# Exponentials over four and two banks by turns in a causal attention kernel

## The diff under test

The 136 banks of a round are cut into 46 groups instead of 68: 22 times four banks and then two, and two groups of two at the end. Two PSUM buffers are left for scores, one of four banks and one of two, used by turns; the six buffers for probabilities alternate in size in the same way. The values' matmuls no longer go by group but by units of four heads (four banks, or the two banks of paired pieces on the diagonal). TensorE's order is one group of scores, then the units whose last bank is two groups back. Groups may cross a query tile's border, units don't. Places of the early work of the feed-forward part are renumbered.

```diff
+BANKS = [(qt, items, tri) for qt, banks in score_banks() for items, tri in banks]
+SIZES = [4, 2] * 22 + [2] * 2
 def score_groups():
-    groups = []
-    for qt, banks in score_banks():
-        for i in range(0, len(banks), 2):
-            groups.append((qt, banks[i:i + 2], i == len(banks) - 2))
-    return groups
+    ends = list(itertools.accumulate(SIZES))
+    assert ends[-1] == len(BANKS)
+    return [list(range(e - n, e)) for n, e in zip(SIZES, ends)]
+
+def value_units():
+    units = []
+    for qt in reversed(range(NQT)):
+        mine = [b for b, bank in enumerate(BANKS) if bank[0] == qt]
+        cuts = [mine[0:4], mine[4:8], mine[8:10]] + [mine[b:b + 4] for b in range(10, len(mine), 4)]
+        units += [(qt, cut, n == 0, n == len(cuts) - 1) for n, cut in enumerate(cuts)]
+    return units
...
-NPB = 9
-NSB = 3
-LAG = 4
+NPB = 6
+NSB = 2
+LAG = 2
...
-        g.probs = [work(f"probs{i}", [P, 2 * QW]) for i in range(NPB)]
+        g.probs = [work(f"probs{i}", [P, max(SIZES[i % 2::2]) * QW]) for i in range(NPB)]
...
-    p_s = [g.psum[:, 2 * QW * i:2 * QW * (i + 1)] for i in range(NSB)]
+    p_s = [g.psum[:, S_BANK[0] * QW:S_BANK[1] * QW], g.psum[:, S_BANK[1] * QW:6 * QW]]
...
-            for i, (qt, banks, ends) in enumerate(GROUPS):
-                n = len(banks) * QW
+            for i, group in enumerate(GROUPS):
+                n = len(group) * QW
                 act.wait_ge(scores_ready, at(u, NGR, i + 1))
-                act.wait_ge(probs_used, at(u, NGR, i + 1))
+                wait(act, probs_used, units_of(u * NGR + i - NPB))
...
-        def body(u, first, last):
-            for i in range(0, NGR, 2):
-                for k in range(i, i + 2):
-                    if k + NSB < NGR:
-                        scores(u, k + NSB)
-                    elif not last:
-                        scores(u + 1, k + NSB - NGR)
...
-                for k in range(i, i + 2):
-                    if k >= LAG:
-                        values(u, k - LAG, last)
-                    elif not first:
-                        values(u - 1, NGR + k - LAG)
+        def in_order(cut):
+            return [(b, item) for k in range(2) for b in cut for item in BANKS[b][1][k:k + 1]]
+
+        def body(u):
+            for i in range(NGR):
+                if i + NSB < NGR:
+                    scores(u, i + NSB)
+                elif u < END:
+                    scores(u + 1, i + NSB - NGR)
...
+                for v, unit in due(u * NGR + i):
+                    values(v, unit)
+
+        def due(step):
+            return [(u, k) for u in range(NU) for k, (_, cut, _, _) in enumerate(UNITS)
+                    if u * NGR + PLACE[cut[-1]][0] + LAG == step]
```

More of the change, by code:

```diff
@@ L15 @@
+import itertools
 from contextlib import ExitStack
@@ L54 @@
 NPIECE = B * NQT
-FLAG_AT = 6
-PROJECT_AT = (12, 14, 22, 24)
-TURN_AT = (38, 48)
+FLAG_AT = 5
+PROJECT_AT = (9, 11, 15, 16)
+TURN_AT = (25, 30)
 class Shared:
@@ L148, in score_banks @@
     return out
+BANKS = [(qt, items, tri) for qt, banks in score_banks() for items, tri in banks]
+SIZES = [4, 2] * 22 + [2] * 2
 def score_groups():
-    groups = []
-    for qt, banks in score_banks():
-        assert len(banks) % 2 == 0
-        for i in range(0, len(banks), 2):
-            groups.append((qt, banks[i:i + 2], i == len(banks) - 2))
-    return groups
+    ends = list(itertools.accumulate(SIZES))
[8 more added lines that the diff above has]
+    return units
 def in_turn(banks):
@@ L171 @@
 GROUPS = score_groups()
+UNITS = value_units()
 NGR = len(GROUPS)
-NPB = 9
-NSB = 3
-LAG = 4
-assert NGR % 2 == 0
-HAS_TRI = [any(tri for _, tri in banks) for _, banks, _ in GROUPS]
+NUN = len(UNITS)
+NPB = 6
+NSB = 2
+LAG = 2
+assert NGR % 2 == 0 and NPB % 2 == 0
+S_BANK = [0, max(SIZES[0::2])]
+PLACE = {b: (i, n) for i, group in enumerate(GROUPS) for n, b in enumerate(group)}
+UNIT_OF = {b: k for k, (_, cut, _, _) in enumerate(UNITS) for b in cut}
+HAS_TRI = [any(BANKS[b][2] for b in group) for group in GROUPS]
 NMASK = sum(HAS_TRI)
 FIRST = {}
[L181 to L184, removed]
+for _b, (_qt, _items, _) in enumerate(BANKS):
+    FIRST.setdefault(_items[0][0] // KPQ, PLACE[_b][0])
+QFIRST = {qt: min(PLACE[b][0] for b, bank in enumerate(BANKS) if bank[0] == qt) for qt in range(NQT)}
+LAST = {qt: max(PLACE[b][0] for b, bank in enumerate(BANKS) if bank[0] == qt) for qt in range(NQT)}
+LAST_UNIT = {qt: max(k for k, unit in enumerate(UNITS) if unit[0] == qt) for qt in range(NQT)}
 def build(nc, x, wq, wk, wv, wo, qw, kw, cos, sin, wffn, w1s, w2s, h1s, h2s, w3s, out):
@@ L1080, in put_mask @@
             wait_apart(pool, passed, probs_ready, at(u, NGR, i + 1 + NSB))
-            mask(probs[turn_of(u, i, NPB)], [tuple(tri) for _, tri in GROUPS[i][1]]).then_inc(masked, 1)
+            mask(probs[turn_of(u, i, NPB)], [tuple(BANKS[b][2]) for b in GROUPS[i]]).then_inc(masked, 1)
         MASKS = [i for i in range(NGR) if HAS_TRI[i]]
@@ L1088, in gpsimd @@
         for i in MASKS:
-            if i > LAST[NQT - 1] and i == min(k for k in MASKS if k > LAST[NQT - 1]):
+            if i == QFIRST[NQT - 2]:
                 for k in range(4):
@@ L1096, in scalar, with units_of @@
         act.nop().then_inc(probs_ready, NSB)
+        def units_of(n):
+            return n // NGR * NUN + UNIT_OF[GROUPS[n % NGR][-1]] + 1 if n >= 0 else 0
         def body(u, first):
-            for i, (qt, banks, ends) in enumerate(GROUPS):
-                n = len(banks) * QW
+            for i, group in enumerate(GROUPS):
+                n = len(group) * QW
                 act.wait_ge(scores_ready, at(u, NGR, i + 1))
-                act.wait_ge(probs_used, at(u, NGR, i + 1))
+                wait(act, probs_used, units_of(u * NGR + i - NPB))
                 nc.scalar.activation(probs[turn_of(u, i, NPB)][:, 0:n], p_s[turn_of(u, i, NSB)][:, 0:n],
@@ L1111, in tensor @@
     def tensor(pe):
-        pe.nop().then_inc(probs_used, NPB)
         def scores(u, i):
-            qt, banks, _ = GROUPS[i]
             for piece in range(NQT):
@@ L1118, in scores @@
                     pe.wait_ge(k_in[piece], at(u, NDMA, NDMA))
-            if i == 0 or GROUPS[i - 1][0] != qt:
-                pe.wait_ge(q_in[qt], at(u, NDMA, NDMA))
+            for qt in range(NQT):
+                if i == QFIRST[qt]:
+                    pe.wait_ge(q_in[qt], at(u, NDMA, NDMA))
             pe.wait_ge(probs_ready, at(u, NGR, i + 1))
+            banks = [BANKS[b][1:] for b in GROUPS[i]]
             for n, (kb, h, q0, w, c) in in_turn(banks):
+                qt = BANKS[GROUPS[i][n]][0]
                 rows = slice((h % 2) * PARTS, (h % 2 + 1) * PARTS)
@@ L1128, in scores, with values @@
             ins.then_inc(scores_ready, 1)
-        def values(u, i, last=False):
-            qt, banks, ends = GROUPS[i]
+        def values(u, unit):
+            qt, cut, begins, _ = UNITS[unit]
             order = NQT - 1 - qt
-            if i == 0 or GROUPS[i - 1][0] != qt:
+            i = PLACE[cut[-1]][0]
+            if begins:
                 pe.wait_ge(o_copied, at(u, NQT, order + 1))
-                if last and order == 1:
+                if u == 0 and unit == 0:
+                    pe.wait_ge(prepared.lo_ready, prepared.n)
+                if u == END and order == 1:
@@ L1136, in values @@
                     pe.wait_ge(y_used, 2)
-                if last and order == 2:
+                if u == END and order == 2:
                     pe.wait_ge(xs_ready, 4)
             if qt == NQT - 1:
-                piece = min(kb for items, _ in banks for kb, *_ in items) // KPQ
+                piece = min(kb for b in cut for kb, *_ in BANKS[b][1]) // KPQ
                 pe.wait_ge(v_in[piece], at(u, 16, 16))
             pe.wait_ge(probs_ready, at(u, NGR, i + 1 + NSB))
-            if HAS_TRI[i]:
+            if any(BANKS[b][2] for b in cut):
@@ L1144, in values @@
                 pe.wait_ge(masked, at(u, NMASK, sum(HAS_TRI[:i + 1])))
[L1145 to L1150, removed]
@@ L1151, in values @@
-            ins.then_inc(probs_used, 1)
-        def body(u, first, last):
-            for i in range(0, NGR, 2):
-                for k in range(i, i + 2):
-                    if k + NSB < NGR:
-                        scores(u, k + NSB)
-                    elif not last:
-                        scores(u + 1, k + NSB - NGR)
-                if first and i == 0:
+            for b, (kb, h, q0, w, c) in in_order(cut):
+                group, n = PLACE[b]
+                ins = pe.matmul(p_o[order % 2][h * STRIP:(h + 1) * STRIP, q0:q0 + w],
+                                V[:, kb, h, :], probs[turn_of(u, group, NPB)][:, n * QW + c:n * QW + c + w],
+                                start=(kb == KPQ * qt), stop=(kb == (0 if qt else 3)),
+                                skip_group_check=True)
@@ L1161, in body @@
+            ins.then_inc(probs_used, 1)
+        def in_order(cut):
[6 more added lines that the diff above has]
```

(31 more changed lines are left out.)

## The program it belongs to

```python
attn = jnp.einsum('bhqd,bhkd->bhqk', q, k) * scale
causal = jnp.triu(jnp.full((T, T), -jnp.inf, dtype=attn.dtype), k=1)
attn = jax.nn.softmax(attn + causal[None, None, :, :], axis=-1)
out = jnp.einsum('bhqk,bhkd->bhqd', attn, v)
```

## The kernel as it stood

| what | value |
|---|---|
| median of 3 runs | 1314.7 us (1311.63 to 1314.78) |
| profiled execution, its own time | 1312.48 us |
| its span in the trace | 1310.5 us |
| TensorE, ScalarE, VectorE, GpSimd busy, whole span | 1284.2, 746.0, 758.8, 187.0 us |
| from 100 to 560 us (attention): TensorE, ScalarE busy | 456.23, 451.96 of 460 us |
| from 660 us on (feed-forward): TensorE, ScalarE busy | 639.72, 158.53 of 650 us |
| TensorE's granted clock, mean | 0.994 of full speed |

### One profiled run, no edit

How to read it: one execution, slowest core, us unless ns; L and a number is a source line. 1 busy time by engine, 2 the same in 40 slices (tenths; PEclk the granted TensorE clock), 3 DMA queues, 4 the chain that set the end, 5 groups by cost and what they waited for, 6 DMA issues and landing times.

```text
span 1310.5 us, 23246 instructions
## 1 busy us (share of the span) xinstructions
PE 1284.2 (98%) x7498; PEld 810.0 (62%) x7498; DVE 758.8 (58%) x1455; ACT 746.0 (57%) x987; POOL 187.0 (14%) x336
## 2 busy tenths in 40 slices
PE   6998999999999999999999999999999999999996
PEld 3665333333333333333788888888888888888885
DVE  6997174737373744345763846728557375483733
ACT  4677999999999999999422212212232122221311
POOL 4767030303131211122000000000000000000000
PEclk9998999999999999999999999999999999999999
DMA  5589745454354444330120100201102001020000
GB/s 189 212 265 254 234 122 127 122 127 128 114 141 123 133 121 128 92 101 5 42 57 1 51 14 2 62 0 48 16 0 64 0 32 32 0 59 5 17 1 19
DMA packets 96389, 106.81 MB, mean 82 GB/s; under 512 B 43568, under 2 KB 57776, under 8 KB 94896
## 3 DMA queue, kind: packets, MB, share of 16 engines
q1 hardware_dynamic: 96304, 105.73, 28.6%
HBM read 68.45 MB, written 33.55 MB: 78 GB/s over the span
## 4 chain that ended last, share of the span: by engine, by line
PE 89%; DVE 5%; issue 2%; SPq 2%; DMA 1%; ACT 1%; POOL 0%; DVEq 0%; ACTq 0%; POOLq 0%
PE psum L1585 49%; PE psum L1147 22%; PE psum L1124 16%; PE psum L1282 2%; DVE ra L645 1%; DVE lo L567 1%; SPq L680 1%; DMA qk_parts<-lo 1%; DVE ms L586 1%; DVE rb L647 1%; SPq L420 1%; DVE g_stats L518 1%; DMA X<-x 1%; DVE ri L592 0%; ACT probs L1103 0%
## 5 line engine op out<-in xcount | busy, mean ns | idle before, releaser
L1103 ACT ACTIVATE probs<-psum 128x1024 f32<-128x1024 f32 x544 | 499.8, 1295 | 3.6 <-PE psum L1124 3.5
L1147 PE MATMUL psum<-probs,V 128*32 128x512 f32 (+3 forms) x2560 | 304.9, 540 | 0.0
L1124 PEld LDWEIGHTS psum<-QT,KT 64*128 64x128 f32 x1280 | 108.9, 185 | 239.0 <-ACT probs L1103 194.3
L1663 ACT ACTIVATE temp<-psum,S_scales 128x512 f32<-128x512 f32 x128 | 86.6, 688 | 269.0 <-PE psum L1585 258.9
L1124 PE MATMUL psum<-QT,KT 64*128 64x512 f32 (+3 forms) x1280 | 231.9, 435 | 3.8 <-ACT probs L1103 1.8
L1585 PE MATMUL psum<-ha_s,Wr 128*128 128x512 f32 x1024 | 235.1, 391 | 0.0
L1585 PE MATMUL psum<-hb_s,Wr 128*128 128x512 f32 x1024 | 233.4, 389 | 0.0
L1585 PEld LDWEIGHTS psum<-ha_s,Wr 128*128 128x128 f32 x1024 | 192.2, 188 | 40.1
L1585 PEld LDWEIGHTS psum<-hb_s,Wr 128*128 128x128 f32 x1024 | 192.2, 188 | 39.9
L1073 POOL TENSOR_SCALAR_AFFINE_SELECT probs<-probs 128x256 f32<-128x256 f32 x256 | 105.3, 432 | 369.2 <-ACT probs L1103 366.0
L1683 DVE CAST ha_s<-temp 128x512 fp32r<-128x512 f32 x128 | 54.7, 427 | 145.5 <-ACT temp L1663 143.3
(11 more groups left out here) (99 smaller groups left out, 873.8 us busy)
## 6 DMA issues: line engine op xcount, KB each, us to landing
KT<-qk_parts SPq DMA_DIRECT2D x256, 64.0 KB, 2.5
QT<-qk_parts SPq DMA_DIRECT2D x256, 64.0 KB, 2.4
staged<-wffn SPq DMA_DIRECT2D x11, 1024.0 KB, 5.4
v_all<-vst SPq DMA_DIRECT2D x8, 1024.0 KB, 5.4
qk_parts<-hi SPq DMA_DIRECT2D x16, 512.0 KB, 5.6
qk_parts<-lo SPq DMA_DIRECT2D x16, 512.0 KB, 7.1
V<-v_all SPq DMA_DIRECT2D x32, 256.0 KB, 3.2
x_in<-x SPq DMA_DIRECT2D x9, 512.0 KB, 3.9
```

The costliest lines, as they stand in the source:

```text
L1103: nc.scalar.activation(probs[turn_of(u, i, NPB)][:, 0:n], p_s[turn_of(u, i, NSB)][:, 0:n], ACT.Exp).then_inc(probs_ready, 1)
L1124: ins = pe.matmul(p_s[turn_of(u, i, NSB)][:, n * QW + c:n * QW + c + w], KT[rows, h // 2, kb * P:(kb + 1) * P], QT[rows, h // 2, qt * QW + ...
L1147: ins = pe.matmul(p_o[order % 2][h * STRIP:(h + 1) * STRIP, q0:q0 + w], V[:, kb, h, :], probs[turn_of(u, i, NPB)][:, n * QW + c:n * QW + c ...
L1663: nc.scalar.activation(dst, bank[n % NBK][:], ACT.Gelu, scale=S[:, layer, m:m + 1]).then_inc(h23_ready, 1)
```

## Timing with the edit

Change in run time: +2.0%.

The changed kernel takes 1339.88 us, the one before 1313.67 us in the same rounds: ratio 1.0203, interval 1.019 to 1.0216, 26.2 us slower. The span of its profiled execution is 1338.5 us, at a mean granted clock of 0.993 against 0.994 before. The time lies in attention; from the end of the last exponential to the end of the program it is 682.6 us before and 682.8 us after.

A forecast was written before the change was run, and what follows sets the result against it. ScalarE's exponentials were taken to bound attention; TensorE's uneven value units with a single four-bank buffer would add about 15 us, the feed-forward part nothing: 1314.7 + 15 is 1330 us, range 1304 to 1345.

The forecast's parts named there:

- The bound: Attention: ScalarE sets the pace, its 544 exponentials 499.8 us busy and 3.6 us idle.
- The gain of fewer exponentials: ScalarE in attention: 176 fewer exponentials save some 0.07 us each, at most 12 us over 181 pairs.
- The refill of the four-bank buffer: Single four-bank score buffer: scores, exponential and two handoffs take 2.77 us, about what six banks cost before.
- The gain is gone before TensorE's order is counted: Attention: the single four-bank buffer's 2.77 us loop alone uses up the at most 12 us saved on exponentials.
- The heavy pair: TensorE, pair of steps with two value units: 0.67 + 0.33 + 2 x 0.99 = 2.98 us between four-bank scores.
- The light pair: Pair of steps with one value unit: held by its four-bank buffer, 2.77 us.
- 64 stretches of twelve banks: Off the diagonal: twelve banks take 5.75 us against 5.51, 0.24 us more in each of some 64, about +15 us.
- Diagonal stretches stay about level: Attention's diagonal: less TensorE work there, so about no change in time.

## Looking back

### Why the prediction was close, and which steps missed

**Main cause.** The change gave up the third score buffer while value units fall unevenly on the steps. In every second pair of steps off the diagonal TensorE has two units and the scores of six banks to do, 3.08 us from one four-bank group's scores to the next; ScalarE has work for 2.71 us. TensorE can't prepare the next scores earlier: the only four-bank buffer comes free when its exponential ends, and by then the second unit stands ahead of the scores in TensorE's order. So ScalarE stands idle, 0.29 us eight times a round and 0.83 us at a round's end, 3.15 us in every round between the first and the last, where the kernel before had none. Shown by four runs: with the units spread evenly, all else as changed, the kernel took 1323.0 us instead of 1339.9; with the second unit of the heavy pairs cut to 32 columns 1317.7; with the units kept but two-bank groups and three buffers 1314.2, as before the change (1313.7), and from there the loss of the third buffer alone cost 40 us (1354.6).

**The bound, right.** ScalarE set the pace of attention before (3.6 us idle beside 499.8 busy), and the loss is its idle time afterwards, 30.0 us.

**The gain of fewer exponentials, within its bound.** The prediction put it at no more than 12 us, 0.07 us per removed instruction. Its own figures give 0.10 us (0.919 us less 1024 columns of 0.8 ns), so that the smaller figure was luck. A pair of four and two banks back to back takes 2.71 us against 2.757 for the same six banks, 0.05 us per removed instruction and some 8 us over 181 pairs. It does not show in the busy time (500.5 us), since each gap ends an overlap: 0.1 us of fill and tail that neighbours hide. By the Trainium skill, ScalarE: Activation LUTs, section "What ACT_TABLE_LOAD costs", an activation with immediate operands takes 186 ns and 0.833 ns a column, and neighbours overlap by about 93 ns. For 1024 columns alone that is an estimated 1.04 us, and the trace has 1.02 us, with 0.1 us of overlap. By the same figures an instruction among neighbours costs 186 less 93 ns beyond its columns; for 176 instructions that is an estimated 16 us, and the traces give half of it.

**The refill of the four-bank buffer, wrong.** "The gain is gone before TensorE's order is counted" was the step: from the scores of four banks to the next scores in the same buffer, 0.73 us of scores, 1.9 us of exponential and two handoffs of 0.07 us were to make 2.77 us. (The terms given for the exponential add up to 1.84 us; rounding them up to 1.9 met the 1.89 measured.) The loop measured 0.73 + 0.02 + 1.89 + 0.04 = 2.68 us. The handoffs were 0.06 us together instead of 0.14, and the loop just fits into ScalarE's 2.71 us: with the units spread evenly, nine pairs ran through it in 24.54 us without a gap. It leaves no slack, but it costs nothing by itself.

**The heavy pair, right in kind, too small.** For TensorE's work in a pair of steps with two units 2.98 us were forecast, 3.08 measured: two scores alone take 0.42 us to the next instruction, not half of the 0.67 that four take. The light pair, with one unit, came out at 2.70 instead of 2.77, and both together, twelve banks, at 5.79 us against 5.75 forecast and 5.51 before; that the sum came so near is luck, as the two errors partly cancel. Over 64 stretches of twelve banks that is 18 us instead of 15.

**"Diagonal stretches stay about level", wrong.** This is the larger part of what the prediction missed. Per round, 46 exponentials back to back would take 22 x 2.71 + 2 x 0.919 = 61.5 us; the changed kernel's round lasts 65.64 us (from 258.37 to 324.01 us, first exponential to first exponential), 62.33 before the change. The eight gaps of 0.29 us, with 0.1 us of lost overlap each, make 3.1 of the difference. The gaps of 0.20 and 0.63 us at the end of a round, with theirs, make the other 1.0: some 8 us over eight rounds, which the prediction had at nothing. The exponentials there are of the diagonal, but the units that TensorE still has to do are not: two of them, with their scores, keep it for 2.92 us (254.74 to 257.66), while ScalarE has only two groups of two banks, 1.84 us. When the second of these units was cut to 32 columns, the 0.63 us was gone and the 0.20 us behind the first one stayed.

Nor are the eight gaps all off the diagonal, where the prediction had put them. Two of them follow the first two units of a new query tile's diagonal, which take 1.00 us each like units off the diagonal. So the count of eight in a round, 64 in all, was luck: six off the diagonal and two on it. The two kernels that relieved only units off the diagonal kept these two at 0.29 us, and ended 10 and 4 us above the time before. No kernel with relieved diagonal units was run.

**The sum.** Forecast 1330 us, +15; measured 1339.9, +26. The direction and the main mechanism held, the size was short by the end of the rounds (8 us) and by the heavy pairs (3 us).

### What to carry to other kernels

Merging instructions of the engine that bounds saves their fixed part only while that engine never stops; each new gap costs the gap and the fill that overlap used to hide. Before a buffer is given up for larger pieces, add up what the producer has to do, in its program order, between the moment its buffer comes free and the next time the consumer needs it; take the worst pair of steps and not the average, since without a spare buffer nothing evens them out. Here the average load of TensorE fitted, (3.08 + 2.15) / 2 = 2.6 us a pair against 2.71, where 2.15 is the light pair without its wait (2.70 - 0.55), and still the heavy pairs, every second one off the diagonal, came late.

### What the runs showed of the hardware beyond that

- The handoffs between ScalarE and TensorE are short: 0.04 us from the end of an exponential to the scores that waited for it, 0.02 us from the last score to the exponential (by the chain of waits, where ends of matmuls are modelled).
- The mean record of an exponential tells whether ScalarE was fed ahead: 1400 ns for 1024 columns with three buffers, where one came every 0.92 us, and 1023 ns with two, where one came every 1.00 us ((524.5 + 20.5) / 544). Longer records went with the faster kernel, since a record's length holds time spent behind its neighbour: in the steady rounds before the change exponentials ended every 0.91 or 0.92 us, while most of them started 0.90 us apart, so that records grew by some 0.01 us from one to the next, stretch by stretch. Costs are to be taken from the spacing of ends, not from records.
